# Attention weights from two kept products instead of a running maximum, totals held in PSUM over a tile

**Profile.** One profiled execution on the slowest core, in us unless ns is written; L12 is line 12 of the kernel. 1 busy time (PEld: TensorE's weight loads), 2 busy tenths in 40 slices (PEclk: granted clock), 3 DMA queues, 4 the chain that ended last, 5 costly groups with the idle time before them and its releaser, 6 DMA issues. The chain is left out here.

```text
span 5004.7 us, 72580 instructions
## 1 busy us (share of the span) xinstructions
PE 3154.4 (63%) x16499; PEld 2329.9 (47%) x16500; DVE 3072.0 (61%) x7378; ACT 1801.8 (36%) x3688; POOL 1953.4 (39%) x1879
## 2 busy tenths in 40 slices
PE   0531065698798695377844799768244566666667
PEld 0431055586686584355632344456223344444445
DVE  8887687687688656244537754542456666666663
ACT  0143043476575121144421544322123443433332
POOL 1136400200200251677732000036377776766651
PEclk9999999899898697588977899889667788888889
DMA  1412244552552323211225454422443333333340
GB/s 33 78 20 45 19 169 197 182 158 83 192 157 82 115 65 107 93 37 37 42 58 201 148 174 159 155 82 66 142 99 98 98 95 84 92 85 86 80 73 22
DMA packets 316390, 501.29 MB, mean 100 GB/s; under 512 B 142854, under 2 KB 230989, under 8 KB 314152
## 3 DMA queue, kind: packets, MB, share of 16 engines
q1 hardware_dynamic: 188710, 259.82, 16.5%
q0 software_dynamic: 83376, 189.53, 14.8%
q10 hardware_dynamic: 44114, 50.05, 2.9%
HBM read 366.97 MB, written 137.50 MB: 101 GB/s over the span
## 5 line engine op out<-in xcount | busy, mean ns | idle before, releaser
L2399 POOL DMA_INDIRECT l3a_got<-rows,l3a_idx x832 | 909.3, 1093 | 372.1 <-issue 251.6
L2488 PE MATMUL ps<-l3a_v,ident 128*128 x1016 | 381.4, 539 | 514.6 <-DVEq L2631 513.0
L1660 PE MATMUL ps<-l0a_all_rows,l0a_w 128*128 128x257 f32 x2500 | 558.4, 384 | 40.8 <-DVE l0a_w L1769 39.7
L2488 PEld LDWEIGHTS ps<-l3a_v,ident 128*128 128x128 f32 x1016 | 257.6, 265 | 620.6 <-issue 565.4
L1660 PEld LDWEIGHTS ps<-l0a_all_rows,l0a_w 128*128 128x128 f32 x2500 | 472.9, 191 | 127.0 <-issue 57.4
L2070 PE MATMUL ps<-l2a_table,l2a_count 128*128 128x512 bf16 x1875 | 409.3, 381 | 38.2 <-ACT l2a_count L1995 38.2
L2861 POOL DMA_INDIRECT l1a_got<-rows,l1a_idx x336 | 335.6, 999 | 117.4 <-issue 117.4
L2434 ACT ACTIVATE l3a_v<-ps,l3a_older x816 | 186.1, 290 | 408.3 <-PE ps L2493 347.2
L2070 PEld LDWEIGHTS ps<-l2a_table,l2a_count 128*128 128x128 bf16 x1875 | 184.0, 98 | 263.8 <-issue 46.1
L2624 DVE TENSOR_TENSOR l3a_v<-l3a_got,ps 128x2048 f32 x127 | 290.5, 2287 | 1.1 <-issue 1.1
L2884 PE MATMUL ps<-xt,l1w_w 128*128 x640 | 194.6, 460 | 119.4 <-ACT l1a_h L2939 74.4
(11 more groups left out here) (1017 smaller groups left out, 6643.3 us busy)
## 6 DMA issues: line engine op xcount, KB each, us to landing
l0a_held<-counts SPq DMA_DIRECT2D x130, 640.0 KB
counts<-count_held SPq DMA_DIRECT2D x13, 3200.0 KB
l2a_held<-counts SPq DMA_DIRECT2D x65, 640.0 KB, 3.8
l3a_got<-rows,l3a_idx POOLq DMA_INDIRECT x832
l_y<-l1a_y_sb ACTq DMA_DIRECT2D x20, 640.0 KB, 3.2
l2a_table<-rows SPq DMA_DIRECT2D x16, 640.0 KB, 5.2
l2a_state<-l1a_fresh ACTq DMA_DIRECT2D x1, 9984.0 KB
l2a_seen<-l2a_state POOLq DMA_DIRECT2D x12, 768.0 KB, 6.0
```

The costliest lines, as they stand in the source:

```text
L1660: ins = pe.matmul(sums_of(n, k, D + 1), w[:, at, k * P:(k + 1) * P], all_rows[:, at, 1:RW], start=(at == 0), stop=(at == HI - 1))
L2399: pool.indirect_dma_start(out=got[:, at:at + RW], out_offset=None, in_=rows[:, :], in_offset=bass.IndirectOffsetOnAxis(ap=idx[:, a, k:k + ...
L2488: ins = pe.matmul(totals(o), c.ident[:, :], rows_now[:, k, :, :].rearrange("p h d -> p (h d)"), start=(k == 0), stop=opening and k == ADDE ...
```

**Old kernel.**

- time, median of 3 runs: 5011.81 us (5007.93 to 5014.72)
- span of the profiled execution: 5004.7 us
- PE busy over the span: 3154.4 us (63%)
- DVE busy over the span: 3072.0 us (61%)
- ACT busy over the span: 1801.8 us (36%)
- POOL busy over the span: 1953.4 us (39%)
- gathers of l3a, start of the first and of the last: 3600.9 and 4871.6 us

**Task.**

```python
h = jnp.einsum('nf,fhd->nhd', x, W)              # x: layer-normed, 3125 x 256; 8 heads of 32
a_src = jnp.sum(h * att_src, axis=-1)
a_dst = jnp.sum(h * att_dst, axis=-1)
e = jax.nn.leaky_relu(a_src[src] + a_dst[dst], 0.2)
e_max = jax.ops.segment_max(e, dst, num_segments=N)
e_exp = jnp.exp(e - e_max[dst])
denom = jax.ops.segment_sum(e_exp, dst, num_segments=N)
alpha = e_exp / (denom[dst] + 1e-16)
out = jax.ops.segment_sum(h[src] * alpha[:, :, None], dst, num_segments=N)
x = x + jax.nn.relu(out.reshape(N, -1) + bias)
# then, on layer-normed tokens: top 2 of 8 experts, out = tokens + sum of gate * (gelu(tokens @ w1 + b1) @ w2 + b2)
```

**Patch.** The exponential of a leaky score is the larger of two products: exp(s + d) = exp(s)exp(d) for a positive sum and exp(0.2s)exp(0.2d) otherwise, each being the larger on its side. The first stage now stores with each row the two factors of the source and the score itself (288 words a row instead of 264), with a one at the end of each head's values. The factors are taken against an upper bound of the scores; scores further than 60 below it have factor zero and belong to a later band. The number of bands is computed on the chip from the bound (twice the bound over 60, plus one, as an integer), and the whole attention and expert stage is in a loop over bands. In l3a the weight of an octet is one multiply, one maximum and, at a tile's ends, one mask. The weights now lie in SBUF (tile p), where they lay in PSUM before. One multiply covers the values and the ones, and TensorE adds up a tile's octets in one PSUM bank with nothing rescaled. The running maximum, the exponentials of each octet and the scaling of older totals by ScalarE are gone. Each tile's end adds its totals to numerators and denominators kept over the bands.

```diff
+        DH, VW = width // H, width + H
+        PW = VW + 2 * H
+        row_width = PW + H
...
+                        ch(dve.tensor_tensor(squares[:, :, :], w[:, :, width:width + H], w[:, :, width:width + H], ALU.mult))
+                        dve.sem_inc(squared, 1)
...
+                def longest():
+
+                    dve.wait_ge(norm_in, 1)
+                    ch(dve.tensor_reduce(edge[:, 3:4], ps[:, 7, 0:H], AX, ALU.max))
+                    dve.sem_inc(bounded, 1)
+
+                def edges():
+
+                    dve.wait_ge(edged, 1)
+                    ch.add(dve.tensor_scalar(edge[:, 0:1], edge[:, 3:4], -1.0, None, ALU.mult))
+                    ch.add(dve.tensor_scalar(edge[:, 1:2], edge[:, 3:4], -SLOPE, None, ALU.mult))
+                    ch.add(dve.tensor_scalar(edge[:, 2:3], edge[:, 3:4], -powers.SPAN, None, ALU.add))
+                    ch(dve.tensor_scalar(bands_f[:, :], edge[:, 3:4], 2.0 / powers.SPAN, 1.0, ALU.mult, ALU.add))
+                    dve.sem_inc(edges_in, 1)
+                    ch(dve.tensor_copy(powers.bands_i[:, :], bands_f[:, :]))
+                    ch(dve.tensor_copy(powers.left[:, :], powers.bands_i[:, :]))
+
+                def cuts(i):
+
+                    dve.wait_ge(raised, i + 1)
+                    for at in (VW, VW + H):
+                        ch.add(dve.scalar_tensor_tensor(turn_rows(i, at, at + H), turn_rows(i, PW, PW + H), edge[:, 2:3], turn_rows(i, at, at + H),
+                                                        ALU.is_gt, ALU.mult))
+                    ch.join()
+                    dve.sem_inc(cut, 1)
...
+                    pe.wait_ge(squared, 1)
+                    for k in range(KT):
+                        ins = pe.matmul(ps[:, 7, 0:H], c.ones[:, :], squares[:, k, :], start=(k == 0), stop=(k == KT - 1))
+                    ins.then_inc(norm_in, 1)
...
+                def raises(i):
+
+                    if i == 0:
+                        act.wait_ge(edges_in, 1)
+                    act.wait_ge(taken, (i + 1) * U)
+                    act.activation(turn_rows(i, VW, VW + H), turn_rows(i, PW, PW + H), ACT.Exp, bias=edge[:, 0:1])
+                    act.activation(turn_rows(i, VW + H, PW), turn_rows(i, PW, PW + H), ACT.Exp, bias=edge[:, 1:2], scale=SLOPE).then_inc(raised, 1)
...
+                    act.activation(edge[:, 3:4], edge[:, 3:4], ACT.Sqrt, scale=1.004 * D).then_inc(edged, 1)
...
+                        pool.wait_ge(cut, t // U + 1)
...
+    PW = VW + 2 * H
+    RW = PW + H
...
-        e, d = sb("e", [P, SLOTS + 1, H]), sb("d", [P, SLOTS + 1, H])
-        rows_v = sb("v", [P, 2, SLOTS + 1, H, DH + 1])
-        masks, nobody = sb("masks", [P, 3, SLOTS, SLOTS]), sb("nobody", [1, RW])
-        top, rden = sb("top", [P, H]), sb("rden", [P, H])
+        q, p = sb("q", [P, SLOTS, 2 * H]), sb("p", [P, SLOTS, H])
+        rows_v = sb("v", [P, 2, SLOTS, H, DH + 1])
+        masks = sb("masks", [P, 2, SLOTS, SLOTS])
...
-        p = ps[:, 7, 0:(SLOTS + 1) * H].rearrange("p (s h) -> p s h", h=H)
...
+        weighed_rows = lambda n: rows_v[:, bass.ds(n % 2, 1), :, :, :].rearrange("p o s h d -> p (o s) h d")
+        totals = lambda t: ps[:, bass.ds(5 + t % 2, 1), 0:VW].rearrange("p o n -> p (o n)")
+
+        def bands_of(eng):
+            eng.wait_ge(known, 1)
+            return eng.value_load(powers.bands_i[0:1, 0:1], min_val=1, max_val=1 << 16)
+
+        def next_band(eng, k):
+            eng.sem_inc(ended, 1)
+            eng.wait_ge(resumed[k], 1)
+            eng.sem_clear(resumed[k])
...
-                def weights(o):
-
-                    act.wait_ge(shifted, 1)
-                    act.sem_clear(shifted)
-                    act.activation(older_of(o), d[:, SLOTS, :], ACT.Exp).then_inc(aged, 1)
-                    act.wait_ge(released, 1)
-                    act.sem_clear(released)
-                    act.activation(p, d[:, :, :], ACT.Exp).then_inc(exped, 1)
-
-                def older_totals(t, o):
-
-                    act.wait_ge(aged, 1)
-                    act.sem_clear(aged)
-                    when(act, c, summed, o + t + 2)
-                    for k in range(H):
-                        ins = act.activation(weighed_rows(o)[:, SLOTS, k, :], totals(o - 1)[:, k * (DH + 1):(k + 1) * (DH + 1)],
-                                             ACT.Copy, scale=older_of(o)[:, k:k + 1])
-                    ins.then_inc(scaled, 1)
...
+                def coming_powers():
+
+                    act.wait_ge(apart, 2)
+                    act.activation(coming[:, :, :], coming[:, :, :], ACT.Exp).then_inc(raised, 1)
+
+                with act.Fori(0, bands) as b:
+                    act.sem_inc(hidden, HT)
+                    act.wait_ge(apart, 1)
+                    act.activation(factors[:, :, :], factors[:, :, :], ACT.Exp).then_inc(raised, 1)
+                    act.wait_ge(weights_in, 16 * n_loads)
+                    tiles(act, tile, step, coming_powers)
+                    next_band(act, 2)
...
+                def sums(t, o, opening, closing):
                     when(pe, c, valued, o + t + 1)
-                    rows_now = weighed_rows(o)
+                    rows_now = weighed_rows(o + t)
                     for k in range(ADDED):
-                        ins = pe.matmul(totals(o), c.ident[:, :], rows_now[:, k, :, :].rearrange("p h d -> p (h d)"),
-                                        start=(k == 0), stop=opening and k == ADDED - 1)
-                    if not opening:
-
-                        when(pe, c, scaled, o)
-                        ins = pe.matmul(totals(o), c.ident[:, :], rows_now[:, SLOTS, :, :].rearrange("p h d -> p (h d)"),
-                                        start=False, stop=True)
+                        ins = pe.matmul(totals(t), c.ident[:, :], rows_now[:, k, :, :].rearrange("p h d -> p (h d)"),
+                                        start=opening and k == 0, stop=closing and k == ADDED - 1, skip_group_check=True)
                     ins.then_inc(summed, 1)
 
                 def tile(t, begins, ends, at):
-                    sums(t, begins // SLOTS, True)
+                    first, last = begins // SLOTS, ends // SLOTS
+                    when(pe, c, drained, t + 1)
+                    sums(t, first, True, False)
                     at(0)
-                    with pe.Fori(begins // SLOTS + 1, ends // SLOTS + 1) as o:
-                        sums(t, o, False)
+                    with pe.Fori(first + 1, last) as o:
+                        sums(t, o, False, False)
+                    sums(t, last, False, True)
...
+                def band_factors():
+
+                    ch(dve.tensor_scalar(dist[:, :, :], er, upper[:, :], None, ALU.add))
+                    ch.add(dve.scalar_tensor_tensor(m[:, :, :], dist[:, :, :], SLOPE, dist[:, :, :], ALU.mult, ALU.max))
+                    ch.add(dve.tensor_scalar(factors[:, :, 0:H], dist[:, :, :], KEPT, 0.0, ALU.mult, ALU.min))
+                    ch.add(dve.tensor_scalar(factors[:, :, H:2 * H], dist[:, :, :], -KEPT, 0.0, ALU.mult, ALU.min))
+                    ch.join()
+                    ch(dve.tensor_tensor(factors[:, :, 2 * H:3 * H], m[:, :, :], ref[:, :, :], ALU.subtract))
+                    ch(dve.tensor_scalar(factors[:, :, 2 * H:3 * H], factors[:, :, 2 * H:3 * H], 0.0, None, ALU.min))
+                    dve.sem_inc(apart, 1)
+                    ch(dve.tensor_scalar(powers.left[:, :], powers.left[:, :], -1.0, None, ALU.add))
+                    ch(dve.tensor_scalar(final[:, :], powers.left[:, :], 0.5, None, ALU.is_lt))
...
+                def next_powers():
+
+                    ch.restart()
+                    ch(dve.tensor_scalar(flags[:, :, :], den[:, :, :], 0.0, 0.5, ALU.is_gt, ALU.subtract))
+                    ch(dve.scalar_tensor_tensor(flags[:, :, :], flags[:, :, :], -2.0 * START, m[:, :, :], ALU.mult, ALU.min))
+                    ch(dve.tensor_tensor(ref[:, :, :], flags[:, :, :], ref[:, :, :], ALU.max))
+                    ch.add(dve.tensor_scalar(upper[:, :], upper[:, :], -SPAN, None, ALU.add))
+                    ch.add(dve.tensor_scalar(lower[:, :], lower[:, :], -SPAN, None, ALU.add))
+                    dve.wait_ge(el_in, 32)
+                    ch.join()
+                    ch.add(dve.tensor_scalar(flags[:, :, :], el[:, :, :], upper[:, :], None, ALU.is_le))
+                    ch(dve.tensor_scalar(coming[:, :, 0:H], el[:, :, :], upper[:, :], 0.0, ALU.subtract, ALU.min))
+                    ch(dve.tensor_scalar(coming[:, :, H:2 * H], coming[:, :, 0:H], SLOPE, None, ALU.mult))
+                    dve.sem_inc(apart, 1)
+                    ch(dve.scalar_tensor_tensor(flags[:, :, :], el[:, :, :], lower[:, :], flags[:, :, :], ALU.is_gt, ALU.mult))
+                    dve.wait_ge(raised, 2)
+                    both = coming[:, :, :].rearrange("p t (a h) -> p t a h", a=2)
```

(210 more changed lines are left out.)

123 lines of the change are left out of this document (64 added, 59 removed).

**After the run.** The edit cost 0.87% of the run time.

| | before | after |
|---|---|---|
| time, median | 5010.43 us (5007.93 to 5014.72, 4 runs) | 5056.57 us (5051.61 to 5060.05, 4 runs) |
| ratio to before, 95% interval | | 1.0087 (1.0074 to 1.0100) |
| span of the profiled execution | 5004.7 us | 5050.0 us |
| first gather of l3a, from the span's start | 3600.9 us | 3616.6 us |
| last gather of l3a | 4871.6 us | 4930.4 us |

The change made the kernel 46 us slower, 0.9%. The forecast was slower too, by 100 us.

A forecast was written before the change was run, and what follows sets the result against it. GpSimd's gathers were taken to bound the attention stage. Stalls +178 and waits -95 gave +83 us; first stage +10 and fuller end +7 made 5012 + 100 = 5112 us, predicted as 5110, range 5020 to 5180.

The forecast's parts named there:

- Main cause: Attention stage: VectorE holds GpSimd's gathers up while both its inputs lie in SBUF, now also in the long multiply; +178 us.
- the removal of ScalarE's exponentials and rescaling: Attention stage: this work leaves the chain; on the gathers' path only their 120 us of waits can be won, 95 expected.
- waits for free buffers: Attention stage: GpSimd's gathers wait 120 us for free buffers; 95 us of that was expected to go away.
- gathers stalled longer: Attention stage: multiply and add together stall gathers 2.0 us per octet instead of 0.62, over 127 octets; +178 us.
- first gather later: First stage: two exponentials, table loads and a cut in front of the scatters add about 10 us.
- from the last multiply to the end: End of the attention stage: a fuller end adds about 7 us.
- First stage: Before the gathers: two exponentials, table loads and a cut in front of the scatters, about 10 us more.
- The way to a faster time that was named: Attention stage: multiply with broadcast operand in SBUF does not hold GpSimd up and waits go; 4934 us, faster given 0.17.

**Why the forecast had the side and the cause right and the size wrong.**

**Main cause: right.** The change moved the attention weights of an octet (the eight gathered rows of each node that share a buffer) from PSUM to SBUF, so both inputs of VectorE's long multiply lie in SBUF, and a gather that GpSimd issues while such an instruction runs stands still until it ends. In the changed kernel the gathers' busy time rose from 909 to 1061 us. With the weights alone put back into PSUM, the changed kernel took 4946 us instead of 5057, its gathers 903 us; with the weights alone moved to SBUF, the kernel before took 5089 us instead of 5007, its gathers 1063 us. Gather by gather: in the changed kernel all 127 that began at least 0.05 us into the multiply were held, with its weights back in PSUM none of the 216 that began in it. The Trainium skill, page "SBUF — State Buffer", section "Who interferes with whom", says that a VectorE instruction with two SBUF inputs contends with a GpSimd instruction that reads SBUF; the same page of the Trainium skill, section "SBUF: two separate sides", says that whichever of the two starts first has the shared ports for its whole instruction, and that the other waits. The traces agree for gathers that start second: a gather, which takes its indices from SBUF, ends 0.87 us after the multiply, or the add of the octet's halves (both in SBUF), that it met, whatever was left of it (multiply until 4318.56 us, gather until 4319.43; add until 3838.98, gather until 3839.85). They differ for a VectorE instruction that starts second: 107 of the multiplies began while a gather was under way, and none took over 2.38 us, where the others took 2.36 to 2.40. The Trainium skill, same page, section "Who interferes with whom", also reports a probe in which tensor_tensor did not stall a DMA; for the indirect gathers of this kernel the measurement differs, and it decides.

**The rest of the change pays.** The forecast called the removal of ScalarE's exponentials and rescaling a gain. With the weights in PSUM in both kernels it is worth 61 us (5007 to 4946), with a dearer first stage already paid. The measured outcome, 46 us slower, is this gain less what the place of the weights costs in the changed kernel: 110 us by the medians, 107 when each is set against its own runs of the kernel before.

**The step that failed: the sizes of what is lost and what comes back.** The forecast set 178 us of longer stalls against 95 us of waits for free buffers that go away; the gathers' busy time rose by 152 us, the waits fell by 120, and VectorE's lag behind the gathers, which was left out, gave back another 18. Slower by 100 us was forecast, and the profiled executions differ by 45. Term by term, in us, from the two traces:

| term | forecast | measured |
|---|---|---|
| gathers stalled longer | +178 | +152 (909.3 to 1061.4) |
| waits for free buffers | -95 | -120 (120.4 to 0) |
| time between gathers | 0 | +11 (242.1 to 253.4) |
| first gather later | +10 | +16 (3600.9 to 3616.6) |
| VectorE's lag behind the last gather | 0 | -18 (+13.4 to -4.9) |
| from the last multiply to the end | +7 | +5 (119.7 to 124.5) |
| sum | +100 | +45, by the exact values |

(The 242.1 is the 251.6 of the page less the 9.5 us ahead of the first gather, which the page counts as issue too. The forecast said that 909, 252 and 120 us add up to the 1271 us over which the gathers start; they add up to 1281, and the 10 us between are those 9.5 us and the last gather's own time.)

The +11 belongs to the waits. Before, 39 of the 831 gaps between gathers ended with a free buffer and are counted whole as waits; the usual 0.30 us between two gathers is in each of them and does not go away. So the 120 us of waits were worth 109.

Three terms carry the miss.

- The lag was left out. Before, the last multiply started 13.4 us after the last gather (4885.0 and 4871.6), since VectorE was behind, and for the last octet it stood idle for 7.18 us until ScalarE's exponentials came:

```profile
4884.80 0.27 DVE L2623 COPY l3a_v<-ps 128x64 f32 x1 [7.18 <-ACT ps L2426]
4884.95 2.29 DVE L2624 TENSOR_TENSOR l3a_v<-l3a_got,ps 128x2048 f32 x1
```

  After, the last multiply starts 4.9 us before the last gather, which belongs to a spare octet (4925.5 and 4930.4; 127 octets worked on, 24 of them a second time, are 103, and 104 are gathered). The forecast counted only the waits that GpSimd shows. A consumer that makes the gathers wait also ends late, and that part comes back as well.
- The waits went wholly; the forecast left 25 us of them standing without saying why. They go for two reasons that the forecast did not keep apart. Slower gathers alone take most of them: with only the weights moved to SBUF, the kernel before had 33 us of waits left of its 120. The freed chain alone takes most of them too: with the weights in PSUM, the changed kernel had 46 left. With both, none was left.
- The stalls were sized a little high, 2.0 us for each of the 127 octets worked on. I took what each gather lasts over 1.00 us and put it down to the VectorE instruction that was under way 0.13 us after the gather's start. After the change that gives 197 us in the multiply (1.55 us each, forecast 1.71), 24 us in the add (0.19 each, forecast 0.3) and 10 us in shorter steps, most of them the new ones at a tile's end; before, 75 us in the add (0.59 each). The forecast took a stall as the whole time from the gather's start to the multiply's end. But only 0.87 us of a held gather follow the multiply's end, and a free one takes 1.00: it loses 0.13 us less than the time from its start to that end. Each of the 127 multiplies held just one gather, which had started 0.05 to 1.31 us after it, 0.68 us on average: 2.36 - 0.68 - 0.13 = 1.55 us. The next gather starts 0.87 + 0.30 us after the multiply's end and finds little of the add left.

**First stage: right in kind, short by 6 us or more.** Its scatters to DRAM now wait for each turn's exponentials and cut, and the last of them starts 10.3 us later (3590.34 and 3600.64). The other 5.4 us lie between it and the first gather (10.5 and 16.0 us). One pair of traces does not fix this to the microsecond: with the same first stages, the first gather started at 3597.5 us in the kernel before with its weights in SBUF and at 3622.2 in the changed kernel with its weights in PSUM, so the term lies between 16 and 25 us.

**The way to a faster time that was named** (the broadcast operand in SBUF does not hold GpSimd up, 4934 us) did not come about. Where the stall in the multiply was taken away, by putting the weights back into PSUM, the kernel took 4946 us, near that price, though 46 us of waits for free buffers stayed where it had left 25.

**What to carry to other kernels.**

While GpSimd issues gathers back to back, ask of every long VectorE instruction beside them whether both its tensor inputs lie in SBUF; keeping the small one of the two in PSUM did not slow the multiply (2354 against 2360 ns here; the step that writes the weights took 238 ns instead of 226) and was worth 81 and 110 us in two forms of this kernel. When a change replaces an algorithm and moves a buffer, price the move by itself: here the algorithm was 61 us better and the move hid it. And when a stage's consumer holds its producer up, add the consumer's lag after the producer's last step to the waits that the producer shows. Both shrink when the consumer gets faster, and also when the producer gets slower: the weights' move alone made the gathers of the kernel before 154 us busier, and 88 us of waits paid for more than half of it.

**What the runs showed of the hardware.**

- What decides is when the gather starts. One that starts before the VectorE instruction is not held at all: the gather at 4315.38 us took 1.00 us although the multiply began at 4316.20, while it ran, and so did the 20 that started up to 0.13 us ahead of a multiply and three that started 0.003 to 0.007 us into it. A gather that starts at least 0.05 us into such a multiply was held every time in the changed kernel, until the multiply's end, and then needed 0.87 to 0.88 us. So the price of an instruction that is longer than the step from gather to gather is estimated as its length, less half that step (0.65 us) and 0.13 us: 1.58 us for the multiply, where 1.55 were measured.
- The hold is one-sided here: the multiply's 127 durations lie between 2357 and 2397 ns with both inputs in SBUF, although 107 of them began while a gather was under way, while the gathers range from 994 to 3172 ns.
- Wider rows cost the gathers' issue nothing: 1085 ns a gather with 288 words and the weights in PSUM, 1093 with 264.
